# A decoder layer on one core: the bonus product moved from ScalarE and GpSimd to VectorE, with the engines' orders planned anew

## What was changed

VectorE multiplies the bonus bank with the values and writes the values' place; the copy by ScalarE and the product by GpSimd are gone, and `kur` is free once TensorE has read it. All the lists in TIMES, the choice of PSUM banks in BANK_OF and the fillers are new. Of the lists, the diff below keeps those of VectorE's key products, the first products of the feed-forward part (`mul`), the scans, and TensorE's fillers and sums.

```diff
-FILLS = [3, 9, 1, 4, 24, 2, 6, 7, 7, 5, 5, 1]
+FILLS = [3, 5, 4, 4, 7, 11, 6, 4, 5, 10, 2, 5, 4]
 TIMES = {
     "vector": {
...
+        "bonus": [37, 99, 117, 196],
-        "kv": [15, 21, 26, 29, 35, 37, 41, 43, 82, 91, 94, 102, 106, 110, 114, 120, 124, 127, 131, 144, 150, 160, 165,
-            170, 176, 193, 200, 206, 211, 216, 220, 224],
+        "kv": [15, 22, 25, 29, 33, 38, 39, 44, 81, 92, 98, 104, 108, 112, 118, 123, 127, 130, 134, 143, 153, 163, 169,
+            173, 179, 197, 203, 210, 214, 219, 224, 229],
...
-        "mul": [97, 101, 105, 109, 113, 115, 118, 123, 161, 164, 167, 169, 174, 175, 182, 187, 210, 214, 215, 219, 223,
+        "mul": [97, 101, 107, 111, 116, 119, 122, 126, 164, 167, 168, 172, 176, 178, 183, 194, 215, 218, 221, 223, 227,
...
-        "scan": [16, 19, 22, 24, 27, 30, 32, 33, 36, 38, 39, 40, 42, 44, 45, 46, 88, 90, 92, 93, 98, 99, 103, 104, 107,
+        "scan": [16, 20, 23, 24, 27, 28, 31, 34, 35, 36, 40, 41, 42, 43, 45, 47, 90, 91, 93, 95, 100, 102, 105, 106,
...
     "act": {
-        "bonus": [25, 61, 87, 128],
...
     "pool": {
-        "bonus": [22, 43, 81, 105],
...
     "tensor": {
-        "fill": [10, 17, 33, 36, 39, 41, 44, 47, 49, 52, 58, 61],
+        "fill": [10, 15, 17, 35, 39, 41, 44, 47, 50, 52, 54, 58, 61],
...
-        "sum": [18, 28, 38, 40, 79, 97, 105, 114, 129, 138, 156, 162, 189, 200, 213, 216],
+        "sum": [22, 29, 37, 40, 85, 98, 105, 116, 129, 137, 157, 163, 190, 203, 213, 218],
...
 # ScalarE
                 elif kind == "ku":
                     taken(act, "proj", 4 * i + K)
                     if i:
-                        act.wait_ge(S["bonus_done"], i)
+                        act.wait_ge(S["job_done"], job_no("bonus", i - 1))
...
-                elif kind == "bonus":
-                    act.wait_ge(S["job_done"], job_no("bonus", i))
-                    act.activation(kur[:, :], job_ps[job_bank(("bonus", i))], ACT.Copy).then_inc(bank_used[job_bank(("bonus", i))], 1)
 # GpSimd
-                elif kind == "bonus":
-                    taken(pool, "bonus", i)
-                    pool.wait_ge(S["vlo_ready"], i + 1)
-                    if i == 0:
-                        pool.wait_ge(S["spread_done"], FIRST)
-                    pool.tensor_tensor(unit(V, i), kur[:, :], unit(V, i), ALU.mult).then_inc(S["bonus_done"], 1)
 # TensorE
                 elif kind == "addb":
-                    pe.wait_ge(S["bonus_done"], i + 1)
+                    taken(pe, "bonus", i)
                     pe.wait_ge(loaded["const"], 16)
                     pe.matmul(sum_ps, ident, unit(V, i), start=False, stop=False).then_inc(S["bonus_added"], 1)
 # VectorE
+                elif kind == "bonus":
+                    bank = job_bank(("bonus", i))
+                    dve.wait_ge(S["job_done"], job_no("bonus", i))
+                    dve.wait_ge(S["vlo_ready"], i + 1)
+                    if i == 0:
+                        dve.wait_ge(S["spread_done"], FIRST)
+                    dve.tensor_tensor(unit(V, i), job_ps[bank], unit(V, i), ALU.mult).then_inc(bank_used[bank], 1)
```

More of the change, by code:

```diff
@@ L70 @@
 BANK_OF = {
[L71 to L76, removed]
+    "attT": [RIGHT, RIGHT, RIGHT, LEFT],
+    "bonus": [RIGHT, LEFT, RIGHT, LEFT],
+    "energy": [RIGHT, RIGHT, LEFT, LEFT],
+    "proj": [SUMS, LEFT, SUMS, RIGHT, LEFT, LEFT, RIGHT, LEFT, RIGHT, LEFT, RIGHT, RIGHT, LEFT, RIGHT, LEFT, RIGHT],
+    "qk": [RIGHT, LEFT, LEFT, RIGHT],
+    "x1T": [RIGHT, LEFT, LEFT, RIGHT, RIGHT, RIGHT, RIGHT, RIGHT],
     "x2T": [RIGHT, LEFT, LEFT, RIGHT, LEFT, RIGHT, LEFT, RIGHT],
     "xm": [RIGHT, LEFT, LEFT, RIGHT, LEFT, RIGHT, LEFT, RIGHT],
-    "y": [LEFT, RIGHT, LEFT, RIGHT, LEFT, RIGHT, RIGHT, LEFT],
+    "y": [LEFT, RIGHT, LEFT, RIGHT, RIGHT, LEFT, RIGHT, RIGHT],
 }
-FILLS = [3, 9, 1, 4, 24, 2, 6, 7, 7, 5, 5, 1]
+FILLS = [3, 5, 4, 4, 7, 11, 6, 4, 5, 10, 2, 5, 4]
 STATS_ON = [["vector", "vector", "vector", "vector"], ["vector", "vector", "vector", "vector"], ["vector", "vector", "vector", "vector"], ["act", "act", "act", "vector"]]
@@ L85 @@
         "G": [14],
-        "add": [139, 154, 205, 208, 250, 251, 262, 265],
-        "bits": [17, 18, 20, 23, 25, 34, 48, 50, 55, 59, 62, 67, 70, 84, 86],
-        "fin": [54, 58, 130, 132, 178, 179, 230, 231],
+        "add": [142, 157, 209, 213, 254, 255, 265, 269],
+        "bits": [17, 18, 19, 21, 32, 46, 52, 53, 56, 59, 72, 74, 76, 85, 87],
+        "bonus": [37, 99, 117, 196],
+        "fin": [54, 58, 133, 135, 181, 182, 233, 236],
         "first_w": [12],
-        "flat": [7],
+        "flat": [8],
@@ L91 @@
         "gmax": [11],
         "init": [0],
-        "kv": [15, 21, 26, 29, 35, 37, 41, 43, 82, 91, 94, 102, 106, 110, 114, 120, 124, 127, 131, 144, 150, 160, 165,
-            170, 176, 193, 200, 206, 211, 216, 220, 224],
-        "max": [28, 47, 63, 100],
-        "mix": [2, 3, 4, 5, 6, 9, 10, 13],
-        "mul": [97, 101, 105, 109, 113, 115, 118, 123, 161, 164, 167, 169, 174, 175, 182, 187, 210, 214, 215, 219, 223,
[4 rows of a table removed]
-        "post": [65, 66, 140, 141, 186, 189, 237, 241],
-        "pre": [60, 64, 135, 137, 183, 185, 235, 239],
@@ L104 @@
-        "recip": [31, 52, 80, 119],
-        "rows3": [159, 171, 228, 229, 256, 261],
-        "scan": [16, 19, 22, 24, 27, 30, 32, 33, 36, 38, 39, 40, 42, 44, 45, 46, 88, 90, 92, 93, 98, 99, 103, 104, 107,
-            108, 111, 112, 116, 117, 121, 122, 125, 126, 128, 129, 133, 138, 147, 148, 157, 158, 162, 163, 166, 168,
-            172, 173, 177, 180, 194, 195, 201, 202, 207, 209, 212, 213, 217, 218, 221, 222, 225, 226],
-        "spread_w": [8],
[4 rows of a table removed]
-        "weight": [49, 51, 53, 56, 71, 74, 75, 85, 87, 89, 95, 96],
@@ L115 @@
-        "x2lo": [81, 83, 155, 156, 203, 204, 248, 249],
+        "kv": [15, 22, 25, 29, 33, 38, 39, 44, 81, 92, 98, 104, 108, 112, 118, 123, 127, 130, 134, 143, 153, 163, 169,
+            173, 179, 197, 203, 210, 214, 219, 224, 229],
+        "max": [26, 48, 62, 103],
+        "mix": [2, 3, 4, 5, 6, 7, 9, 10],
+        "mul": [97, 101, 107, 111, 116, 119, 122, 126, 164, 167, 168, 172, 176, 178, 183, 194, 215, 218, 221, 223, 227,
[4 rows of a table added]
+        "post": [64, 65, 144, 145, 189, 190, 241, 244],
+        "pre": [60, 63, 138, 141, 186, 188, 239, 242],
@@ new lines @@
+        "recip": [30, 51, 69, 113],
+        "rows3": [162, 177, 234, 237, 264, 266],
+        "scan": [16, 20, 23, 24, 27, 28, 31, 34, 35, 36, 40, 41, 42, 43, 45, 47, 90, 91, 93, 95, 100, 102, 105, 106,
+            109, 110, 114, 115, 120, 121, 124, 125, 128, 129, 131, 132, 136, 139, 148, 151, 160, 161, 165, 166, 170,
+            171, 174, 175, 180, 185, 198, 199, 205, 206, 211, 212, 216, 217, 220, 222, 225, 226, 230, 231],
+        "spread_w": [13],
[4 rows of a table added]
+        "weight": [49, 50, 55, 66, 70, 75, 84, 86, 88, 89, 94, 96],
@@ L116 @@
+        "x2lo": [82, 83, 158, 159, 207, 208, 252, 253],
         "xx": [1],
@@ L118 @@
     "act": {
-        "attT": [26, 32, 53, 111],
-        "bonus": [25, 61, 87, 128],
-        "c16": [15, 19, 31, 34, 44, 55],
-        "codes": [5, 6, 14],
+        "attT": [25, 31, 67, 108],
+        "c16": [13, 19, 32, 44, 49, 54],
+        "codes": [5, 6, 22],
         "decay": [0],
-        "exp": [16, 27, 37, 69],
-        "gelu": [60, 62, 68, 70, 74, 76, 79, 84, 106, 110, 113, 114, 118, 120, 124, 125, 139, 142, 144, 147, 148, 153,
-            154, 157, 171, 174, 176, 177, 180, 183, 184, 187],
@@ L127 @@
[L127 to L135, removed]
[5 rows of a table removed]
@@ L141 @@
[L141 to L144, removed]
+        "exp": [15, 27, 36, 72],
+        "gelu": [56, 64, 68, 70, 73, 76, 79, 83, 105, 107, 109, 112, 116, 117, 120, 123, 135, 137, 138, 141, 145, 146,
+            150, 153, 167, 169, 171, 175, 177, 178, 181, 183],
+        "ihi": [65, 66, 71, 74, 75, 80, 81, 84, 106, 110, 114, 115, 118, 119, 122, 129, 136, 140, 142, 144, 147, 151,
+            152, 154, 170, 172, 174, 176, 179, 180, 184, 185],
@@ L145 @@
+        "ku": [9, 23, 61, 103],
+        "mixs": [7, 11, 12, 30, 35, 37, 50, 52, 59, 62, 77, 78],
+        "norm3": [113, 121, 157, 158, 187, 188],
+        "parts": [14],
+        "proj": [1, 3, 8, 16, 18, 21, 51, 53, 55, 57, 58, 69, 87, 89, 91, 94],
+        "qk": [10, 24, 26, 39],
+        "soft": [17, 29, 41, 82],
[5 rows of a table added]
+        "vhi": [2, 20, 60, 90],
+        "vmid": [4, 28, 63, 98],
+        "x1T": [42, 43, 95, 96, 128, 130, 161, 162],
+        "x2hi": [47, 48, 101, 102, 133, 134, 165, 166],
     },
@@ L146 @@
     "pool": {
-        "atti": [13, 27, 36, 85],
-        "bonus": [22, 43, 81, 105],
[L149 to L155, removed]
@@ L156 @@
-        "rest1": [0, 20, 45, 77],
+        "atti": [16, 26, 38, 81],
+        "ilo": [43, 47, 51, 55, 57, 61, 63, 64, 85, 87, 91, 92, 95, 97, 98, 100, 108, 111, 112, 114, 117, 121, 122,
+            123, 124, 125, 126, 127, 128, 129, 130, 131],
+        "kur": [5, 36, 49, 96],
```

(44 more changed lines are left out.)

## The computation

```python
def step(S, inp):
    r_t, k_t, v_t = inp
    kv = k_t[..., :, None] * v_t[..., None, :]
    o = jnp.einsum('bhi,bhij->bhj', r_t, S + u[None, :, :, None] * kv)
    S = w[None, :, :, None] * S + kv
    return (S, o)
...
o = o.reshape(Bx, Tx, Cx)
y = o * g @ Wo.T
...
x = _layernorm(x + attn(x))
x = _layernorm(x + xattn(x, ctx_1024))     # softmax(query key^T) mixed into x
x = _layernorm(x + ffn(x))                 # gelu(x Wg^T) * (x Wu^T), times Wd^T
```

## Baseline

| | before |
|---|---|
| time, median of 3 runs | 274.07 us |
| profiled execution | 276.58 us |
| its span in the profile | 274.8 us |
| TensorE matmul busy | 251.8 us (92%) |
| VectorE busy | 221.4 us (81%) |
| GpSimd busy | 167.3 us (61%) |
| ScalarE busy | 160.0 us (58%) |
| chain that ended last | TensorE 70%, VectorE 19%, issue 6%, DMA 2% |

### Profiler output for the unedited kernel

The page is one execution under the profiler, slowest core; times in us unless marked ns, Lnnn a source line. Parts: engine busy times, 40 slices in busy tenths (PEclk is TensorE's granted clock), DMA queues, the critical chain, the costliest instruction groups (busy, mean ns, idle before and its releaser), DMA issues.

```text
span 274.8 us, 4827 instructions
## 1 busy us (share of the span) xinstructions
PE 251.8 (92%) x1713; PEld 181.4 (66%) x1713; DVE 221.4 (81%) x347; ACT 160.0 (58%) x293; POOL 167.3 (61%) x150
## 2 busy tenths in 40 slices
PE   2596999998599999999998999999999999999993
PEld 2453365344358677687784687778777778888882
DVE  5699999999969999898999798879989946622322
ACT  3379394279548769864067568371463863368840
POOL 0335999867314889989977379619668950032510
PEclk9979599999779999999999999999999999999999
DMA  5995999601200000100000120000000001000011
GB/s 170 369 385 125 145 154 143 94 0 46 91 0 1 4 0 16 45 0 2 0 4 0 43 56 8 32 0 2 0 0 2 0 5 38 2 0 2 0 41 38
DMA packets 11527, 14.18 MB, mean 52 GB/s; under 512 B 2800, under 2 KB 9584, under 8 KB 11120
## 3 DMA queue, kind: packets, MB, share of 16 engines
q1 hardware_dynamic: 11504, 13.87, 21.3%
HBM read 11.05 MB, written 1.25 MB: 45 GB/s over the span
## 4 chain that ended last, share of the span: by engine, by line
PE 70%; DVE 19%; issue 6%; DMA 2%; SPq 1%; ACT 1%; DVEq 0%; ACTq 0%
PE ps L829 30%; PE ps L964 15%; DVE state L1049 5%; PE ps L871 5%; PE ps L844 4%; PE ps L861 4%; DVE ps L1042 3%; PE ps L933 3%; PE ps L918 3%; PE ps L945 3%; DVE w L436 2%; DMA z<-scale_flat 2%; SPq L485 1%; PE ps L878 1%; DVE magnitude L1101 1%
## 5 line engine op out<-in xcount | busy, mean ns | idle before, releaser
L750 POOL TENSOR_TENSOR state<-state,proj 128x512 f32<-128x512 f32 x64 | 81.9, 1297 | 12.7 <-DVE state L1049 12.6
L829 PE MATMUL ps<-late,w 128*128 128x256 f16 x768 | 89.5, 273 | 0.1
L829 PEld LDWEIGHTS ps<-late,w 128*128 128x128 f16 x768 | 74.3, 98 | 19.9 <-issue 7.4
L1049 DVE TENSOR_TENSOR_SCAN state<-decays,ps 128x512 f32<-128x512 f32 x64 | 75.3, 1207 | 0.7
L473 POOL TENSOR_TENSOR inter<-gelu,inter 128x512 f16<-128x512 f32 x32 | 36.9, 1159 | 44.7 <-ACT inter L734 44.7
L964 PE MATMUL ps<-w,inter 128*128 128x256 f16 x384 | 45.4, 273 | 0.0
L1042 DVE TENSOR_TENSOR ps<-ps,proj 128x1020 f32<-128x1020 f32 x32 | 39.1, 1222 | 6.7 <-PE ps L861 6.5
L964 PEld LDWEIGHTS ps<-w,inter 128*128 128x128 f16 x384 | 37.5, 98 | 7.1 <-issue 1.4
L844 PE MATMUL ps<-mix,wproj 128*128 128x256 f32 x128 | 32.2, 402 | 5.7 <-DMA wproj<-w_chan 5.0
L1185 DVE SCALAR_TENSOR_TENSOR gelu<-ps,gm,gelu 128x512 f32<-128x512 f32 x32 | 23.4, 738 | 14.9 <-PE ps L829 11.2
L844 PEld LDWEIGHTS ps<-mix,wproj 128*128 128x128 f32 x128 | 25.1, 203 | 13.1 <-DMA wproj<-w_chan 5.0
(11 more groups left out here) (115 smaller groups left out, 306.2 us busy)
## 6 DMA issues: line engine op xcount, KB each, us to landing
inter<-packed SPq DMA_DIRECT2D x2, 1024.0 KB, 8.5
w<-scale_parts SPq DMA_DIRECT2D x16, 128.0 KB, 7.7
vstack<-vparts SPq DMA_DIRECT2D x48, 32.0 KB, 1.9
wproj<-w_chan SPq DMA_DIRECT2D x4, 256.0 KB, 3.6
late<-packed SPq DMA_DIRECT2D x1, 1024.0 KB, 12.2
xtok<-x_tok SPq DMA_DIRECT2D x4, 256.0 KB, 7.1
split_down<-scale_parts SPq DMA_DIRECT2D x8, 128.0 KB, 13.5
xT<-x_chan SPq DMA_DIRECT2D x3, 256.0 KB, 7.9
```

The lines of the kernel that those rows point to most:

```text
L750: pool.tensor_tensor(state[:, i % RING, :], state[:, i % RING, :], unit(R, b), ALU.mult)\
L829: mm = pe.matmul(bank[:, T * half:T * half + T], w16[:, w, k, a, n * P:n * P + P], x2T16[:, b % 2, x, k, :], start=(at == 0), stop=(at == 5))
L1049: dve.tensor_tensor_scan(state[:, i % RING, :], decays[:, :], ps[:, kv_bank(i), :], 0.0, ALU.mult, ALU.add)\
```

## Forecast, written ahead of the run

The prediction took VectorE as the limit ahead of about 85 us and TensorE from there on. Its terms, 0.6 + 0.3 - 0.86 - 1.20 = -1.2 us, gave 272.8 us, with a range of 268.5 to 277.0 us.

## Timing with the edit

New time over old: 1.0121, so slower.

The kernel after took 278.02 us (median; 277.07 to 278.20) against 274.07 us before. The ratio is 1.0121, with a 95% interval of 1.0070 to 1.0172: slower by about 3.3 us.

What follows compares the result with a forecast made beforehand.

Steps and rivals of the forecast that it cites:

- TensorE sets the time from about 85 us on.: From 85 us to the end: TensorE is the limit, busy 24.95 of 25 us to 110 us and near that afterwards.
- The share of 24.95 in 25 us: TensorE's busy time between 85 and 110 us in the kernel before, given as the sign that TensorE sets the time.
- One key product moves behind the first product of the feed-forward part: -1.20 us.: VectorE's list: a key product of the next batch moves behind the first feed-forward product, counted as 1.20 us gained.
- The estimate of 0.60 us: Each new 512-element VectorE product from PSUM, taken as half of a 1020-element product's 1.20 us; 2.4 us in all.
- The 0.6 us charged for the first: The first new VectorE product falls where VectorE is full, so it was to cost 0.6 us.
- the 0.3 us for the second: The second new product falls where VectorE is busy 24.35 of 25 us; a cost of 0.3 us was charged.
- 0.86 us for the earlier last sum of batch 0: Fewer fillers ahead of batch 0's last sum let it come earlier; only VectorE's 0.86 us of idle time counted as gain.
- batch 1's scan then starts late beside the feed-forward part, where neither engine has room: Rival at the feed-forward part: with fewer fillers also lowering the clock, 277 us; slower by over 1% had chance 0.24.
- The second half of that rival: Fewer fillers lower the clock further than the 0.77 granted from 70 to 85 us; part of the 277 us case.

Runs made afterwards that it cites:

- the second profile of before: The kernel before, unchanged, executed and profiled once more: 274.40 us, 0.9994 of before; the profiled execution took 274.16 us.
- the old code in the new orders: Kernel after with ScalarE copying the bonus bank to its own buffer and GpSimd multiplying again, at hand-chosen list places; no VectorE bonus product: 279.51 us, 1.0193 of before.

## Review

### Why the prediction was wrong

The prediction was 272.8 us, with a range up to 277.0 us; the kernel took 278.02 us, 1.0121 of before (1.0070 to 1.0172).

**The main cause.** The feed-forward matmuls come in groups of 12, each into one PSUM bank, and VectorE holds the bank of the second group until scan 18 (the third of batch 1) is done. In the new lists, two 16-bit products of weights and scales (scale products) stand ahead of scans 16 to 18, and three GpSimd instructions run beside them. The two products take 4.50 us together, where they take 2.35 us when GpSimd does not slow them down. The second group starts 8.79 us after the first instead of 7.27 us, TensorE is idle for 1.60 us ahead of it, and the stretch from the first group to the end is 192.8 us instead of 189.5 us. With VectorE's list changed so that the scans come first, the kernel took 275.08 us, 1.0036 of before, and the stretch 190.7 us; with GpSimd's list alone changed, so that two of the three instructions come later, 275.38 us, 1.0050 and 191.5 us. With matmuls moved into the idle time alone, the stretch stayed at 192.8 us: the wait came back at the next group, for scan 19. So VectorE's order gives back 2.1 of the 3.3 us, and moving GpSimd's instructions alone 1.4 us. Of the 1.2 us that remain with the scans first, none shows as a wait of TensorE, which is idle for 5.6 us of the stretch there and before, and 7.4 us in the kernel after; 0.66 us is work (the transposes of one batch, 0.44 us, and one spread, 0.22 us) that stands ahead of the first group in the old list and behind it in the new; the rest was not taken apart.

**"TensorE sets the time from about 85 us on."** This is the step that failed, and with it the sum has no term for what VectorE does ahead of the feed-forward groups, which cost TensorE the 1.60 us. The share of 24.95 in 25 us was read as a limit, but in that stretch VectorE is full too (24.35 us before), and there scan 18 ends just when TensorE's projections do, so TensorE does not wait. When the scan ends later, it waits: 0.53 us with two GpSimd instructions moved, 1.60 us in the kernel after. What decides here is the wait that ends last at the start of the feed-forward part: a bank, freed by VectorE.

**"One key product moves behind the first product of the feed-forward part: -1.20 us."** Wrong as a term. That product stands behind scan 19 in the old list and in the new one, so it delays no scan that lends a bank to the second or third group. In the old list it does stand ahead of VectorE's first feed-forward product, but TensorE did not wait for that one, so moving the key product gave nothing back. The term that counts there is what stands ahead of scan 18, and it grew: one more scale product (1.22 us) between the end of the layer norms and scan 18, and two that run at 2.25 us each.

**The price of the product on VectorE.** The estimate of 0.60 us was nearly right: it takes 0.66 us. The 0.6 us charged for the first and the 0.3 us for the second came out otherwise in place, and nearly in sum, which was luck: with the new code alone in the old orders the kernel took 276.25 us, 1.0030 of before (0.9987 to 1.0074), about 0.8 us, of which 0.60 us is TensorE's wait at the second product, and none was seen at the first. The Trainium skill, Perfetto Trace Analysis, section "Optimizing Scalar/DVE Operations", says that moving operations between GpSimd and VectorE might not help, as they share a read port. The 1.0030 agrees that it did not help; no run here shows that the port is the reason, as this product reads one of its operands from PSUM.

**The fillers.** The prediction counted 0.86 us for the earlier last sum of batch 0, with 7 instead of 24 filler matmuls ahead of it. The sum did come earlier: VectorE takes it up 35.87 us after the first scan in the kernel after, against 38.30 and 37.23 us in the two profiles of before. Little of that reached the first feed-forward group, which starts 63.97 us after the first scan, against 66.04 and 64.70 us, and 0.66 us of the difference is the work that now stands behind that group's start. The clock was low at other places in each of these executions, so a gain of this size ahead of the group is neither shown nor ruled out; in the whole time none is left.

**The other side.** The prediction's rival, "batch 1's scan then starts late beside the feed-forward part, where neither engine has room", with 277 us, came near what happened: scan 16 starts 4.04 us after the first group, against 1.39 us in the second profile of before. The prediction gave slower by over 1% a chance of 0.24, and it named neither the bank nor the slowed products. The second half of that rival, a lower clock through fewer fillers, did not happen: the mean granted clock from 70 to 85 us is 0.77 before and after.

### What to carry to other kernels

Where two engines are both full, do not take the busier one as the limit: look for the first wait at the start of the stretch, follow it to the instruction that frees it (here a PSUM bank lent to another engine), and count what stands ahead of that instruction in its engine's list. A moved or replanned instruction also changes which instructions of VectorE and GpSimd run beside each other, so a duration read in one trace (1.2 us) does not hold in the new order (2.25 us); price such an instruction by its range over the trace, not by its fastest case. When single executions spread by 2%, compare from an event behind which two profiles of the same kernel agree.

### What the runs showed of the hardware

A VectorE product of two SBUF operands (128x2048, 16 bit) takes 1.19 to 1.22 us alone and up to 2.30 us beside GpSimd instructions on SBUF, and the GpSimd instructions lengthen as well: GpSimd's product of keys and receptance for batch 1 took 2.25 us beside them and 1.27 us when it was moved behind them. The wait counts as busy time in both rows, so it does not appear as idle time of either engine. Scans and products that read one operand from PSUM keep their time beside GpSimd: in the kernel after, a key product of VectorE took 1.20 us and two scans 2.32 us beside GpSimd, and a scan with GpSimd idle 1.22 us. Which engine loses can change: with the same order of VectorE's work ahead of them, the two products took 4.50 us and GpSimd's mix beside them 1.53 us in the kernel after, and 2.35 us and 3.81 us with the old code in the new orders.

The Trainium skill, SBUF — State Buffer, section "Who interferes with whom", says that a VectorE instruction with two SBUF inputs contends with a GpSimd instruction that reads SBUF, that the one issued first holds the shared ports for its whole instruction, and that one with at most one SBUF input, outside the modes that use two ports, does not contend. These rows agree on who contends: 2.30 against 1.19 us with two SBUF inputs, and 1.20 us unchanged with one. Who goes first cannot be read from the starts in the profile: GpSimd's mix starts 0.32 us ahead of the two products in both kernels (82.66 and 82.98 us; 84.81 and 85.13 us), and the products lose in the one and the mix in the other.
